# Layer 0's query projection ordered by chunks of tokens, with turns, clearing and mask tiles spread among its units

## The edit

- The units run by chunk of tokens first: unit u is chunk u // 8, rows u % 8. Only chunk 0 is turned ahead of unit 0; chunk 1, 2 and 3 are turned after the sixth unit of the chunk before. W_Q is loaded right behind the first chunk of tokens.
- VectorE takes the moments and the normalization of chunk 0 first. GpSimd takes the other roots after its constants.
- `high` and `low` become 8 slots of 512 tokens, each stored by itself, with a semaphore for each slot; W_K and W_V, which overwrite `x`, are loaded after unit 24.
- GpSimd clears `mask_k` in four pieces ahead of its subtractions of units 9 to 12 and `ctx` ahead of unit 13, no longer before unit 0.
- ScalarE makes mask tiles 2, 5, 8 and 11 with their sums; VectorE makes the other nine. The used-key flag is clipped to 1.
- Counting goes after units 7 to 19, positions after unit 21, keys of slots after unit 25, gathers from unit 26.

```diff
 PACKED_KEYS = 416
+Q_SLOTS = 8
+Q_STORES = HD0 // P * NC // Q_SLOTS * 2
 MASKED = -1e30
...
                 kv.hi, kv.lo = ([sb(scope, f"{n}{b}", [P, S], F16) for b in range(2)] for n in ("high", "low"))
-                kv.q_stored = [sem(f"q_stored{b}") for b in range(2)]
+                kv.q_stored = [sem(f"q_stored{b}") for b in range(Q_SLOTS)]
                 kv.key = sb(scope, "key_of_slot", [P, PACKED_TILES], I32)
...
     PROJ, TURN, COUNT = 0, 2, 4
-    FIRST = 4
-    POS_AT, KEY_AT, GATHER_AT = FIRST + KT + 3, FIRST + KT + 7, FIRST + KT + 8
+    FIRST = 7
+    POS_AT, KEY_AT, GATHER_AT = FIRST + KT + 1, FIRST + KT + 5, FIRST + KT + 6
+    TURN_AT = 5
+    CLEAR_AT = FIRST + 2
+    BY_ACT = [t for t in range(KT) if t % 3 == 2]
+    BY_DVE = [t for t in range(KT) if t % 3 != 2]
...
     const_ready, act_cleared = sem("const_ready"), sem("act_cleared")
-    keep_ready = sem("keep_ready")
+    dve_keep, act_keep = sem("dve_keep"), sem("act_keep")
     count_done = sem("count_done")
...
+    def chunk_and_rows(u):
+
+        return u // M, u % M
+
+    def slot(part, u):
+        i = u % Q_SLOTS
+        return part[i // NC][:, i % NC * CHUNK:(i % NC + 1) * CHUNK]
+
     with nc.Block() as block:
...
                 sp.dma_start(x[:, j * Q:(j + 1) * Q, :], tokens(a["x"])[:, j * Q:(j + 1) * Q, :]).then_inc(x_loaded[j], DMA)
-            sp.dma_start(wq[:], a["W_Q"].rearrange("(k p) n -> p k n", p=P)).then_inc(wq_loaded, DMA)
+                if j == 0:
+                    sp.dma_start(wq[:], a["W_Q"].rearrange("(k p) n -> p k n", p=P)).then_inc(wq_loaded, DMA)
             for j, ts in enumerate(MASKS):
...
             sp.dma_start(mask[0:KLAST, KT - 1, :], a["maskT"][(KT - 1) * P:SK, :]).then_inc(mask_loaded[-1], DMA)
-            sp.wait_ge(xT_done, NC * KD)
-            for i, name in enumerate(("W_K", "W_V")):
-                sp.dma_start(kv.w[:, i], a[name].rearrange("(k p) n -> p k n", p=P)).then_inc(kv.loaded, DMA)
-            for m in range(M):
-                sp.wait_ge(q_lo, NC * (m + 1))
-                sp.wait_ge(q_hi, NC * (m + 1))
-                sp.dma_start(d.qh[m * P:(m + 1) * P, :], hi[m % 2][:]).then_inc(q_stored[m % 2], DMA)
-                sp.dma_start(d.ql[m * P:(m + 1) * P, :], lo[m % 2][:]).then_inc(q_stored[m % 2], DMA)
+            for u in range(UNITS):
+                ch, m = chunk_and_rows(u)
+                sp.wait_ge(q_lo, u + 1)
+                sp.wait_ge(q_hi, u + 1)
+                cols = slice(ch * CHUNK, (ch + 1) * CHUNK)
+                sp.dma_start(d.qh[m * P:(m + 1) * P, cols], slot(hi, u)).then_inc(q_stored[u % Q_SLOTS], DMA)
+                sp.dma_start(d.ql[m * P:(m + 1) * P, cols], slot(lo, u)).then_inc(q_stored[u % Q_SLOTS], DMA)
+                if u == (NC - 1) * M:
+                    sp.wait_ge(xT_done, NC * KD)
+                    for i, name in enumerate(("W_K", "W_V")):
+                        sp.dma_start(kv.w[:, i], a[name].rearrange("(k p) n -> p k n", p=P)).then_inc(kv.loaded, DMA)
...
             nc.gpsimd.memset(act2[:], 0.0).then_inc(act_cleared, 1)
-            for j in range(NC):
+
+            def root(j):
                 pool.wait_ge(var_ready, j + 1)
...
                 nc.gpsimd.tensor_tensor(rstd[:, ts], var[:, ts], c.mhalf[:, ts], ALU.pow).then_inc(rstd_ready, 1)
+
+            root(0)
             nc.gpsimd.memset(c.ones[:], 1.0).then_inc(const_ready, 1)
...
             nc.gpsimd.memset(number[:, :, 2], 1.0).then_inc(number_ready, 1)
-
-            nc.gpsimd.memset(kv.ctx, 0.0).then_inc(cleared, 1)
-            nc.gpsimd.memset(mask_k[:], 1).then_inc(cleared, 1)
+            for j in range(1, NC):
+                root(j)
...
             for u in range(UNITS):
+                if CLEAR_AT <= u < CLEAR_AT + PACKED_TILES:
+                    nc.gpsimd.memset(mask_k[:, u - CLEAR_AT, :], 1).then_inc(cleared, 1)
+                if u == CLEAR_AT + PACKED_TILES:
+                    nc.gpsimd.memset(kv.ctx, 0.0).then_inc(cleared, 1)
                 if u == GATHER_AT:
-                    pool.wait_ge(cleared, 2)
+                    pool.wait_ge(cleared, PACKED_TILES + 1)
                     pool.wait_ge(key_ready, 1)
-                m, ch = u // NC, u % NC
                 pool.wait_ge(q_hi, u + 1)
                 pool.wait_ge(q_whole, u + 1)
-                cols = slice(ch * CHUNK, (ch + 1) * CHUNK)
-                nc.gpsimd.tensor_tensor(lo[m % 2][:, cols], whole[u % 2][:], hi[m % 2][:, cols], ALU.subtract).then_inc(q_lo, 1)
+                if u >= Q_SLOTS:
+                    pool.wait_ge(q_stored[u % Q_SLOTS], u // Q_SLOTS * 2 * DMA)
+                nc.gpsimd.tensor_tensor(slot(lo, u), whole[u % 2][:], slot(hi, u), ALU.subtract).then_inc(q_lo, 1)
                 if GATHER_AT <= u < GATHER_AT + PACKED_TILES:
...
         def _(act_e):
-            for n in range(NC * KD):
-                act_e.wait_ge(xT_done, n + 1)
-                ch, k = n // KD, n % KD
-                nc.scalar.copy(xT[:, k, ch * CHUNK:(ch + 1) * CHUNK], psum[:, TURN + n % 2, :]).then_inc(xT_ready, 1)
+            def turned(ch):
+                for k in range(KD):
+                    n = ch * KD + k
+                    act_e.wait_ge(xT_done, n + 1)
+                    nc.scalar.copy(xT[:, k, ch * CHUNK:(ch + 1) * CHUNK], psum[:, TURN + n % 2, :]).then_inc(xT_ready, 1)
+
+            def keep_of(t):
+                r = key_rows(t)
+                act_e.wait_ge(mask_loaded[t // 3], DMA)
+                nc.scalar.activation(keep[0:r, t, :], mask[0:r, t, :], ACT.Copy, bias=1.0, scale=-1.0, accum_out=act2[0:r, t, 0:1]).then_inc(act_keep, 1)
+
+            turned(0)
+            act_e.wait_ge(act_cleared, 1)
             for u in range(UNITS):
-                m, ch = u // NC, u % NC
+                ch, m = chunk_and_rows(u)
                 act_e.wait_ge(q_done, u + 1)
-                if m >= 2 and ch == 0:
-                    act_e.wait_ge(q_stored[m % 2], m // 2 * 2 * DMA)
-                nc.scalar.copy(hi[m % 2][:, ch * CHUNK:(ch + 1) * CHUNK], psum[:, PROJ + u % 2, :]).then_inc(q_hi, 1)
+                if u >= Q_SLOTS:
+                    act_e.wait_ge(q_stored[u % Q_SLOTS], u // Q_SLOTS * 2 * DMA)
+                nc.scalar.copy(slot(hi, u), psum[:, PROJ + u % 2, :]).then_inc(q_hi, 1)
                 if u >= 2:
...
                 nc.scalar.copy(whole[u % 2][:], psum[:, PROJ + u % 2, :]).then_inc(q_whole, 1)
+                if m == TURN_AT and ch + 1 < NC:
+                    turned(ch + 1)
+                if u + 2 - FIRST in BY_ACT:
+                    keep_of(u + 2 - FIRST)
...
-            for j in range(NC + 1):
-                if j < NC:
-                    ts = range(j * Q, (j + 1) * Q)
-                    dve.wait_ge(x_loaded[j], DMA)
-                    for t in ts:
-                        st(V.bn_stats(stats[:, t, :], x[:, t, :]))
-                    st.wait()
-                    for t in ts:
-                        st(V.bn_aggr(mv[:, t, :], stats[:, t, :]))
-                    st.wait()
-                    V.tensor_scalar(var[:, j * Q:(j + 1) * Q], mv[:, j * Q:(j + 1) * Q, 1], EPS, None, ALU.add).then_inc(var_ready, 1)
-                if j >= 1:
-                    dve.wait_ge(rstd_ready, j)
-                    for t in range((j - 1) * Q, j * Q):
-                        V.tensor_scalar(x[:, t, :], x[:, t, :], mv[:, t, 0:1], rstd[:, t:t + 1], ALU.subtract, ALU.mult).then_inc(xn_ready, 1)
+            def moments(j):
+                ts = range(j * Q, (j + 1) * Q)
+                dve.wait_ge(x_loaded[j], DMA)
+                for t in ts:
+                    st(V.bn_stats(stats[:, t, :], x[:, t, :]))
+                st.wait()
+                for t in ts:
+                    st(V.bn_aggr(mv[:, t, :], stats[:, t, :]))
+                st.wait()
+                V.tensor_scalar(var[:, j * Q:(j + 1) * Q], mv[:, j * Q:(j + 1) * Q, 1], EPS, None, ALU.add).then_inc(var_ready, 1)
+
+            def normalize(j):
+                dve.wait_ge(rstd_ready, j + 1)
+                for t in range(j * Q, (j + 1) * Q):
+                    V.tensor_scalar(x[:, t, :], x[:, t, :], mv[:, t, 0:1], rstd[:, t:t + 1], ALU.subtract, ALU.mult).then_inc(xn_ready, 1)
+
+            moments(0)
+            normalize(0)
+            for j in range(1, NC):
+                moments(j)
+                if j >= 2:
+                    normalize(j - 1)
+            normalize(NC - 1)
             dve.wait_ge(act_cleared, 1)
             dve.wait_ge(const_ready, 4)
-            for t in range(KT):
+            for t in BY_DVE:
                 r = key_rows(t)
...
                     V.tensor_tensor_reduce(keep[0:r, t, cols], c.ones_b[0:r, 0:1].broadcast_to([r, HALF]), mask[0:r, t, cols], 1.0, 0.0,
-                                           ALU.subtract, ALU.max, act2[0:r, t, h:h + 1]).then_inc(keep_ready, 1)
+                                           ALU.subtract, ALU.max, act2[0:r, t, h:h + 1]).then_inc(dve_keep, 1)
...
```

(26 more changed lines are left out.)

## The program it belongs to

```python
def _L0_xattn_ref(Q, K, V, attn_mask, W_Q, W_K, W_V, W_O):      # H, DK, DV = 16, 64, 64
    q = (Q @ W_Q).reshape(b, -1, H, DK).transpose(0, 2, 1, 3)
    k = (K @ W_K).reshape(b, -1, H, DK).transpose(0, 2, 1, 3)
    v = (V @ W_V).reshape(b, -1, H, DV).transpose(0, 2, 1, 3)
    scores = jnp.einsum('bhsd,bhtd->bhst', q, k) * scale
    scores = jnp.where(attn_mask[:, None, :, :], -1000000000.0, scores)
    attn = jax.nn.softmax(scores, axis=-1)
    ctx = jnp.einsum('bhst,bhtd->bhsd', attn, v)
    return ctx.transpose(0, 2, 1, 3).reshape(b, -1, H * DV) @ W_O
...
x = x + _L0_xattn_ref(_layernorm(x, axis=-1), ctx_1024, ctx_1024, mask_BxSxS2_bk1, L0_xattn_W_Q, ...)
```

## The kernel as it stood

| | |
|---|---|
| time, median of 3 runs | 1702.86 us (1702.21 to 1705.34) |
| time of the profiled execution | 1699.36 us |
| its span in the trace | 1697.6 us |
| PE, DVE, ACT, POOL busy over the span | 86%, 67%, 53%, 27% |
| granted TensorE clock, mean | 0.927 |
| first matmul of `keys` (start) | 105.07 us |
| first score matmul of layer 0's attention (start) | 158.23 us |

### Its profile

One profiled execution on the slowest core, in us unless ns is written; L12 is line 12 of the kernel. 1 busy time (PEld: TensorE's weight loads), 2 busy tenths in 40 slices (PEclk: granted clock), 3 DMA queues, 4 the chain that ended last, 5 costly groups with the idle time before them and its releaser, 6 DMA issues. The chain is left out here.

```text
span 1697.6 us, 30196 instructions
## 1 busy us (share of the span) xinstructions
PE 1464.4 (86%) x9954; PEld 720.0 (42%) x9955; DVE 1136.7 (67%) x2629; ACT 906.5 (53%) x1904; POOL 463.1 (27%) x399
## 2 busy tenths in 40 slices
PE   6886999999979459997564999999999998729998
PEld 3333444444448436665230233333333323517776
DVE  8914777777735646665687999999999990701111
ACT  3453877777730013332120799999999987202221
POOL 7531666666622523333410000000000000331111
PEclk9987999999989779999775899999999999859999
DMA  6335222226336212110522000000000000423441
GB/s 226 125 117 181 86 86 86 86 86 199 90 109 247 72 54 60 56 51 25 192 85 52 18 18 2 18 19 2 18 18 2 2 2 25 161 104 106 138 147 52
DMA packets 95976, 136.71 MB, mean 81 GB/s; under 512 B 15695, under 2 KB 73942, under 8 KB 95454
## 3 DMA queue, kind: packets, MB, share of 16 engines
q1 hardware_dynamic: 89438, 121.11, 22.7%
q0 software_dynamic: 6400, 13.83, 2.4%
HBM read 78.96 MB, written 60.47 MB: 82 GB/s over the span
## 5 line engine op out<-in xcount | busy, mean ns | idle before, releaser
L2167 ACT ACTIVATE prob<-psum 128x512 f32<-128x512 f32 (+1 forms) x832 | 445.0, 594 | 82.6 <-PE psum L2257 70.8
L2205 DVE TENSOR_REDUCE mx<-psum 128x2 f32<-128x802 f32 x512 | 470.2, 986 | 21.8 <-PE psum L2241 20.8
L2271 PE MATMUL psum<-prob,big 128*32 128x256 f32 (+1 forms) x3328 | 265.9, 392 | 4.6 <-ACT accs L2161 4.6
L849 POOL TENSOR_SCALAR attention_room<-attention_room 128x416 f32<-128x416 f32 x128 | 200.4, 1566 | 172.4 <-DVE attention_room L883 172.3
L2241 PE MATMUL psum<-k,q 48*128 48x401 f16 x1024 | 183.7, 354 | 31.4 <-DVE mx L2205 15.5
L892 DVE CUSTOM_DVE_ANT_0 mask_area<-psum,mask_area 128x416 f32<-128x416 f32 x256 | 140.6, 587 | 52.1 <-PE psum L932 52.1
L859 ACT ACTIVATE attention_room<-mask_area,attention_room 128x416 f32<-128x416 f32 x256 | 162.1, 636 | 21.5 <-DVE attention_room L892 21.5
L2257 PE MATMUL psum<-q,k 49*128 49x512 f16 (+1 forms) x832 | 166.9, 386 | 0.0
L2351 POOL IOTA x_and_y<- 128x16 f32 x1 | 0.2, 161 | 557.9 <-POOLq L2130 557.9
L917 PE MATMUL psum<-mask_area,attention_room 128*64 128x512 f32 (+1 forms) x512 | 137.4, 616 | 1.2 <-DVE big L877 1.2
L868 ACT COPY mask_area<-psum 128x512 f32<-128x512 f32 (+1 forms) x128 | 95.4, 746 | 68.8 <-PE psum L949 61.9
(11 more groups left out here) (269 smaller groups left out, 2103.6 us busy)
## 6 DMA issues: line engine op xcount, KB each, us to landing
xbuf_d<-zeros SPq DMA_DIRECT2D x8, 2064.0 KB, 10.4
big<-in_w SPq DMA_DIRECT2D x16, 1024.0 KB, 9.3
w<-in_w SPq DMA_DIRECT2D x2, 4096.0 KB, 23.6
xbuf_d<-zeros SPq DMA_DIRECT2D x1, 6168.0 KB, 31.4
rows<-xbuf_d SPq DMA_DIRECT2D x8, 771.0 KB, 4.7
rows<-xbuf_d SPq DMA_DIRECT2D x40, 129.0 KB, 2.1
qh_d<-high SPq DMA_DIRECT2D x8, 512.0 KB, 2.6
ql_d<-low SPq DMA_DIRECT2D x8, 512.0 KB, 3.6
```

The source lines that it names most:

```text
L849: nc.gpsimd.tensor_scalar(prob[u % TLAG][:, 0, :], prob[u % TLAG][:, 0, :], recip[:, u % TLAG, 0:1], None, ALU.mult).then_inc(pool_scaled, 1)
L2167: nc.scalar.activation(prob[0:r, i % NP, :], psum[0:r, SCORE + i % SCORE_PLACES, :], ACT.Exp, scale=DK1 ** -0.5).then_inc(exp_done, 1)
L2205: V.tensor_reduce(out, psum[:, place(n):place(n) + G0, 0:MAX_BLOCK], AX.X, ALU.max).then_inc(max_free, 1)
L2271: mm = T.matmul(psum[s * VW:(s + 1) * VW, ACC, cols], vS[0:r, t, h * VW:(h + 1) * VW], prob[0:r, (n * SUB + s) % NP, cols], start=(t == 0 ...
```

## Measured

The edit hardly moved the run time (-0.37%).

The changed kernel takes 1695.30 us (median of 18 runs, 1692.62 to 1699.23), the kernel before beside it 1701.93 us (18 runs, 1699.89 to 1705.34): ratio 0.9963, 95% interval 0.9956 to 0.9970. The profiled execution took 1695.1 us, with a span of 1693.4 us.

The account below looks back on a forecast made before the run. It took layer 0's query stage as paced by TensorE's units up to the last count, then VectorE's chain to the key matmuls. 0.8 us from the count plus 1.5 from the tail made 2.3 us: 1700.5 us, range 1696 to 1705.

Parts of the forecast that it names:

- the eight microseconds in front are spent again: Layer 0's query stage: unit 0 starts near 12.2 us, freeing 8 us, used up by later counting and turns among units.
- The end of the last count, put at 62.2 us plus 1 to 2 us of stalls: Layer 0's query stage: units, turns and counts summed, stalls from GpSimd's mask clears; 64.46 before, 0.8 us gained.
- From the last count on, the chain is the one of before: After the last count: VectorE's any-masks, positions and permutation hold the key matmuls as before; no gain counted.
- TensorE still idles ahead of the key matmuls: Before the key matmuls: four units after the positions are too few to cover VectorE's chain; 4.45 us idle before, stays.
- One unit fewer behind the key matmuls, put at 1.5 us: Behind the key matmuls: six units instead of seven, 1.1 to 1.8 us less until GpSimd's last subtraction.
- The rival that would have made it slower: GpSimd's clearing pieces between subtractions stall the units for their whole 6.92 us, about 1707 us; chance of slower 0.11.

## Looking back

### Why the prediction was wrong

The prediction was 1700.5 us, a gain of 2.3 us, with a range down to 1696 and the largest chance (0.49) on a change within 0.2%; measured were 1695.30 us, 0.37% faster. The direction was right, the gain short by a factor of almost three.

**The main cause of the gain.** Two parts of the change bring it together: ScalarE's four mask tiles bring the last count of mask tiles sooner, and the new order of the units shortens the way from there to the next stage, `keys`. Each was run without the other (us):

| kernel | last count ends | from there to `keys` | `keys` starts | time, median |
|---|---|---|---|---|
| before: old order, VectorE makes all 13 mask tiles | 64.46 | 40.61 | 105.07 | 1701.93 |
| old order, ScalarE makes four of them | 61.94 | 40.66 | 102.60 | 1699.04 |
| new order, VectorE makes all 13 | 68.30 | 37.48 | 105.78 | 1702.06 |
| changed: new order, ScalarE makes four | 62.18 | 37.49 | 99.67 | 1695.30 |

The new order starts its first unit at 12.84 us instead of 20.22, but that alone gains nothing (ratio to the kernel before 1.0004, 0.9995 to 1.0013): the last count, which then waits for VectorE, ends 3.84 us later than before, and the way behind it gets only 3.13 us shorter. With the four tiles on ScalarE the last count ends at about 62 us in either order. What the early start buys is that 20 units instead of 17 lie ahead of the last count, so that fewer lie behind it. The new order needs the clears moved as well: with everything but them, both put back ahead of the first unit in one piece each, TensorE idled 6.11 us and the kernel took 1703.52 us. No run kept the old order and moved only the position and key matmuls among the units, so how much of the shorter way such a move would give by itself stays open.

**That the eight microseconds in front are spent again: right.** Of 7.38 us measured 2.28 are left at the last count, and against the old order with ScalarE's tiles, which ends it at 61.94 us, nothing is.

**The end of the last count, put at 62.2 us plus 1 to 2 us of stalls: mis-sized.** It measured 62.18 without any stall. The stalls were expected where GpSimd clears the mask in pieces between its subtractions; ScalarE waited for GpSimd 0.5 us in all, TensorE not at all. So this term was 2.28 us, not 0.8. That the sum without stalls came out to the digit is luck: the first unit started at 12.84 us instead of 12.2, and the first six units took 12.17 us where 1.8 each were priced, 10.8 together; against that, the two turns took 1.04 us each, behind running matmuls, where the 1.94 of the first one was priced.

**"From the last count on, the chain is the one of before": this step failed.** The way from the last count to the first permutation tile fell from 9.35 to 7.68 us, a gain of 1.67 us that the sum put at nothing, with the same operations of VectorE apart from the clip. The chain was taken for VectorE's own time, but it holds collisions with GpSimd: before, a cast of 13 columns took 1.11 us, a running sum 0.44 and the last step of the positions 1.02, each ending with a subtraction of GpSimd; after, they took 0.18, 0.19 and 0.17, and only the clip was hit (0.98 instead of 0.23). That is about 1.3 of the 1.67 us. The other 0.4 is TensorE's: the position matmuls stand two units and a turn behind the last count instead of four units, and no longer wait for a unit to end. The collisions are seen in the permutation as well, though it was as long before as after, with four subtractions beside it in both: its 13 tiles took 8.83 us with four, 7.93 with three (in the run with the positions a unit later) and 5.24 with GpSimd's subtractions held, 0.90 us for each.

The Trainium skill, SBUF — State Buffer, section "SBUF: two separate sides", calls the ports that VectorE and GpSimd share "an exclusive lock, not a bandwidth split", held for the whole instruction by whoever starts first. The trace agrees: the cast that takes 0.18 us alone took 1.11 and ended 0.03 us after the subtraction that was ahead of it.

**That TensorE still idles ahead of the key matmuls: right,** 3.32 us against 4.45 before, and the stretch from the first permutation tile to them is 8.97 us in both.

**One unit fewer behind the key matmuls, put at 1.5 us: right.** From the key matmuls to the next stage it is 20.84 us instead of 22.29, 1.45 us less. In three traces in which TensorE had no idle time ahead of the key matmuls it was 20.15 us with seven units and 18.96 and 18.97 with six, 1.2 us for the unit.

**The rival that would have made it slower,** the clearing pieces stalling the units for their whole length, didn't happen: the four pieces, 1.80 us each, held no unit. One piece ahead of the first unit is what stalls, by 6.11 us.

In the pair of traces `keys` starts 5.40 us sooner. The other 1.2 us of the medians' difference stay unexplained.

### What to carry to other kernels

Starting the first engine of a pipeline sooner pays only as far as each engine behind it can follow: list for each what it must have done by then, and move that work (mask tiles, clears) as part of the same change. Here the early start alone gained nothing and the moved mask tiles alone 2.7 us, but both together 6.6. When summing a chain of small VectorE operations, look at which of them end together with a GpSimd operation, and price them at their time alone plus some 0.9 us for each collision that VectorE loses; a change that shifts GpSimd's work shifts these too. Take the price of an operation from a row in the same state: a turn behind an idle stretch of TensorE took 1.94 us, one among running matmuls 1.04.
